# Second matmuls of one expert placed between the halves of the next expert's first ones

## The diff under test

The function `down`, which issued the second product of an expert for both halves, issues it for one half m. It is called after each half of the next step's first product, where it was called once after both. It waits for one gated half at a time.

```diff
-            def down(c, e):
+            def down(c, e, m):
                 u = c % 2
-                pe.wait_ge(act_ready, (c * E + e + 1) * 2)
-                if e == 0 and c > 1:
+                pe.wait_ge(act_ready, (c * E + e) * 2 + m + 1)
+                if e == 0 and m == 0 and c > 1:
                     pe.wait_ge(m_out, c - 1)
-                for m in range(2):
-                    ins = mm(acc[u][:], w2[:, e, m, :], act_t[e % 2][m], start=(e == 0 and m == 0), stop=False)
-                ins.then_inc(act_used, 1)
-                if e == E - 1:
+                ins = mm(acc[u][:], w2[:, e, m, :], act_t[e % 2][m], start=(e == 0 and m == 0), stop=False)
+                if m == 1:
+                    ins.then_inc(act_used, 1)
+                if m == 1 and e == E - 1:
                     pe.wait_ge(bc_in[u], (c // 2 + 1) * 16 * (E + 1))
                     mm(acc[u][:], b2, gate_t[u], start=False, stop=True).then_inc(m_ps, 1)
...
                         ins.then_inc(h_ps, 1)
-                    if before is not None:
-                        down(*before)
+                        if before is not None:
+                            down(*before, m)
                     for todo in MOE_PLACE.get(c * E + e, []):
                         side(*todo)
                     before = (c, e)
-            down(*before)
+            for m in range(2):
+                down(*before, m)
```

## What the kernel has to compute

```python
h = jnp.einsum('bsd,edf->bsef', x, W1) + b1        # D = 128, 2*DFF = 512, E = 8
a, g = jnp.split(h, 2, axis=-1)
act = jax.nn.silu(a) * g
expert_out = jnp.einsum('bsef,efd->bsed', act, W2) + b2
return jnp.einsum('bse,bsed->bsd', weights_per_expert, expert_out)
```

## The kernel as it stood

| what | value |
|---|---|
| time, median of 3 | 4484.61 us (4477.01 to 4487.39) |
| profiled execution | 4486.84 us, span 4485.1 us |
| TensorE matmuls (PE) busy | 4253.7 us, 95% |
| ScalarE (ACT) busy | 3228.2 us, 72% |
| VectorE (DVE) busy | 2053.5 us, 46% |
| GpSimd (POOL) busy | 417.6 us, 9% |

### Profiler output for the unedited kernel

How to read it: one execution, slowest core, us unless ns; L and a number is a source line. 1 busy time by engine, 2 the same in 40 slices (tenths; PEclk the granted TensorE clock), 3 DMA queues, 4 the chain that set the end, 5 groups by cost and what they waited for, 6 DMA issues and landing times. The chain is left out here.

```text
span 4485.1 us, 173534 instructions
## 1 busy us (share of the span) xinstructions
PE 4253.7 (95%) x79113; PEld 2423.8 (54%) x79160; DVE 2053.5 (46%) x4484; ACT 3228.2 (72%) x3613; POOL 417.6 (9%) x692
## 2 busy tenths in 40 slices
PE   5999999999999999999999999999999999999996
PEld 2555555555554444444555566666666665555552
DVE  4655444555446566654444443222222233454445
ACT  2787878777884333324888899999999997666660
POOL 1111111100000000000111111100101000000000
PEclk7999999999999999999999999999999999999997
DMA  5433334222232223233333344333333332222210
GB/s 133 119 113 114 98 92 122 77 76 69 76 80 41 67 59 77 60 74 73 95 113 110 109 115 116 97 93 98 94 98 98 96 102 68 65 60 57 57 46 13
DMA packets 173173, 383.31 MB, mean 85 GB/s; under 512 B 35384, under 2 KB 37450, under 8 KB 171852
## 3 DMA queue, kind: packets, MB, share of 16 engines
q1 hardware_dynamic: 132748, 255.94, 21.2%
q0 software_dynamic: 39680, 116.17, 9.9%
HBM read 251.65 MB, written 95.16 MB: 77 GB/s over the span
## 5 line engine op out<-in xcount | busy, mean ns | idle before, releaser
L1000 ACT ACTIVATE ring<-scores 128x1024 f32<-128x1024 f32 x3072 | 2890.0, 1033 | 636.8 <-PE scores L845 631.4
L845 PE MATMUL scores<-ops 96*32 96x256 bf16 (+1 forms) x49152 | 1915.8, 276 | 84.5 <-ACT ring L1000 60.1
L862 PE MATMUL acc<-ring,vop 128*32 128x256 f32 x24576 | 1880.2, 381 | 2.1 <-issue 1.9
L845 PEld LDWEIGHTS scores<-ops 96*32 96x32 bf16 (+1 forms) x49152 | 1085.5, 96 | 1191.9 <-ACT ring L1000 920.3
L862 PEld LDWEIGHTS acc<-ring,vop 128*32 128x32 f32 x24576 | 717.9, 111 | 16.8 <-issue 3.2
L1403 DVE STREAM_TRANSPOSE tq<-acc 128x512 f32<-128x512 f32 x192 | 137.4, 716 | 905.1 <-PE acc L862 834.8
L1024 ACT ACTIVATE ring<-scores,spare 128x512 f32<-128x512 f32 x256 | 175.2, 688 | 493.1 <-PE scores L654 492.9
L654 PE MATMUL scores<-att,weights 128*128 128x512 f32 x1024 | 462.3, 594 | 6.8 <-DVE ring L1486 5.9
L654 PEld LDWEIGHTS scores<-att,weights 128*128 128x128 f32 x1024 | 192.3, 190 | 249.2 <-issue 239.5
L1486 DVE SCALAR_TENSOR_TENSOR ring<-scores,spare,ring 128x512 f32<-128x512 f32 x256 | 190.1, 750 | 282.9 <-ACT ring L1024 282.6
L567 POOL DMA_DIRECT2D att<-anorm x320 | 159.4, 504 | 1306.2 <-DVE anorm L1412 1302.9
(11 more groups left out here) (273 smaller groups left out, 2491.1 us busy)
## 6 DMA issues: line engine op xcount, KB each, us to landing
ops<-qp_scratch SPq DMA_DIRECT2D x672, 128.0 KB
ops<-kp_scratch SPq DMA_DIRECT2D x480, 128.0 KB
qp_scratch<-q_parts POOLq DMA_DIRECT2D x96, 384.0 KB, 3.9
ops<-gate_scratch SPq DMA_DIRECT2D x128, 256.0 KB
val_scratch<-vst POOLq DMA_DIRECT2D x96, 256.0 KB, 4.4
vop<-val_scratch SPq DMA_DIRECT2D x48, 512.0 KB, 3.5
vop<-ktok_scratch SPq DMA_DIRECT2D x48, 512.0 KB, 4.4
att<-anorm POOLq DMA_DIRECT2D x320, 64.0 KB, 2.8
```

The costliest lines, as they stand in the source:

```text
L845: ins = pe.matmul(into[c:c + 32, j * QW:(j + 1) * QW], k_op[g][0:K, j, kt * 128 + c:kt * 128 + c + 32], q_op[g][0:K, j, qq * QW:(qq + 1) * ...
L862: ins = pe.matmul(acc[hf][32 * j:32 * j + 2 * D, lo:lo + QW], v_op[g][:, kt, j, :], ring[:, w % RINGS, j * QW:(j + 1) * QW], start=(kt == ...
L1000: act.activation(vtile[:] if item is None else ring[:, w % RINGS, :], scores[n % 2][:], ACT.Exp, scale=ROUND_SCALE[r]).then_inc(probs_read ...
```

## On the chip

New time over old: 1.0031, so close to no change.

| | before | after |
|---|---|---|
| time, median | 4484.86 us (4477.01 to 4490.69, 16 runs) | 4498.11 us (4494.51 to 4502.48, 16 runs) |
| ratio, 95% interval | | 1.0031 (1.0023 to 1.0039) |
| span of the profiled execution | 4485.1 us | 4494.4 us |
| experts' stage in that execution | 719.9 us | 735.5 us |

The last row is worked out from the traces: from the start of the first matmul of the first product to the start of the last matmul of the second. The medians grew by 13.3 us and the stage by 15.6 us. The rest of the span took 6.3 us less in this pair of traces, and nothing ties that part to the change.

The account below looks back on a forecast made before the run. The experts' stage was taken as bound by TensorE, 98.48 us busy of 100. Waits of 9.4 us, less 1.7 us hidden, plus 1 to 2 us for table loads, gave about +9 us: 4494 us, range 4483 to 4512.

Parts of the forecast that it names:

- No steady stall: Ordinary expert step: gated half ready 3.08 us on, its load due at 3.00; 0.08 us late, hidden in 0.24 us idle.
- The nearer deadline: First half's bank, read by VectorE after side work: 6.00 us of TensorE work instead of 6.85, waits up to 0.86 us longer.
- The sum of about 9 us: Experts' stage: longer load queue waits, less hidden parts, plus slots with table loads; about +9 us in all.
- Its main term: Load queue's 11 existing waits where side work is long: 0.86 us each, 9.4 us, less 1.7 us hidden by seven short ones.
- All steps with table loads of ScalarE: Slots of the experts' stage where ScalarE loads tables: may add 1 to 2 us.
- The way to "not slower": Side work slots: VectorE late from its own backlog, so waits end unmoved; time 4485 us. Within 0.2% had chance 0.43.

Follow-up runs that it names:

- the order with waits of 1.46 us: Against the kernel before: second product taken two steps late, both its matmuls still behind both first halves; 4480.85 us, ratio 0.9997.

## Looking back

### Why the prediction was right, and where it was off

**The main cause.** In the experts' stage TensorE computes an expert's first product in two halves. A step is one expert for one chunk of 512 tokens. A half may overwrite its PSUM bank when VectorE has read what the step before left there. With a matmul of the second product between the two halves, a step's second half ends 0.86 us (two loads with their matmuls of 0.43 us) later against the work that follows it. VectorE and ScalarE start their side work (layer norms, gates and the next attention's projections) only behind that half. So only 6.00 us instead of 6.86 us of TensorE work cover the time that they take for side work and for the next read. Wherever side work is long, TensorE waits up to 0.86 us more: the longest kind of wait went from 1.47 to 2.32 us. Four orders show it. With both matmuls of the second product behind both halves, two steps late, the kernel took 4480.85 us, as fast as before (4481.34 in these runs). Alternating and two steps late, it took 4495.58 us. With both between the halves, two steps late, it took 4522.97 us, and the same wait was 3.18 us. The changed kernel took 4498.11 us against 4484.86, and 4496.86 against 4481.34 when it was run again.

**No steady stall: right.** The second product reads the half that VectorE has gated, and the change makes it due much earlier. The prediction expected no loss in the ordinary step: it put the gated half 0.08 us behind the time when its load is due and inside the 0.24 us in which the load queue idles. (Its 5.14 us for the same distance before the change is one load short; counted like its 3.00 us it is 13 times 0.43, about 5.57 us. Nothing in the sum rests on it.) In these rows of the changed kernel the load starts late, and the first product's load behind the pair is on time:

```profile
1710.43 0.19 PEld L654 LDWEIGHTS scores<-att,weights 128*128 128x128 f32 x1 [0.24 <-issue]
...
1711.03 0.44 PEld L654 LDWEIGHTS acc<-ring,weights 128*128 128x128 f32 x2 [0.41 <-DVE ring L1491]
...
1711.72 0.19 PEld L654 LDWEIGHTS scores<-att,weights 128*128 128x128 f32 x1 [0.24 <-issue]
```

From 1710.43 to 1711.72 are 1.29 us, three times 0.43: nothing is lost, although the load queue idles 0.41 and not 0.24 us. The load is 0.17 us late, twice the forecast 0.08, and still moves nothing. So it is in 75 of the 104 waits of the load queue for a gated half; 25 others are the ordinary 0.24 us. Taking 34 of their 41 us away, with a second product two steps late, was worth at most 1 us of the stage.

**The nearer deadline makes each existing wait up to 0.86 us longer: right for the long ones.** The four long waits of the matmuls grew by 0.85 us each. In one of these steps VectorE's side work started 1.07 us behind the step's first matmul before the change and 1.93 us after it, 0.86 us later.

**The sum of about 9 us: right in direction, but its terms were off.** The stage grew by 15.6 us and the time by 13.3 us. That the forecast came this near is partly luck.

- Its main term took each of 11 existing waits of the load queue at 0.86 us, less 1.7 us that would stay hidden, so 7.7 us. Only the four long ones grew so, 3.4 us together. Three short ones of 0.26 us made their steps 0.45 us longer, two of 0.27 us merely stood behind side matmuls that waited themselves, and two belong to the start of the stage.
- All steps with table loads of ScalarE together were given 1 to 2 us, with no row to size it by. They took 4.4 us: five steps of 0.45 to 0.54 us, among them those three, and three of 0.66 us. Five of the eight had shown no wait before the change, so a list of existing waits isn't a list of what will wait. This error and the one before nearly cancel: 9 us were forecast for the two together, and they took 7.8.
- Two terms were missing. The deadline isn't only the bank's: side matmuls now also come 0.86 us nearer to their inputs, and those that take VectorE's squares cost 2.4 us in three steps. And the clock: after two of the waits of 2.32 us TensorE ran at half clock for some 3.4 us, 1.70 us lost each time, 3.4 us together. Both traces of the changed kernel have it behind two of the four waits, and not behind the same two, while the order with waits of 1.46 us has none in the stage. The 2 us that are left are small changes of many steps.

By the Trainium skill ("TensorE: Matmul & The Clock Gate", section "What's actually happening"), the array's clock is gated by how busy TensorE has been lately, and activity releases the throttle. The traces agree so far: in the changed kernel the waits of 2.32 us are followed by 1.2 GHz in two of four cases, and before the change those of 1.47 us in none. The length of the wait alone doesn't settle it. With both matmuls of the second product between the halves, 1.2 GHz came at three of the four waits of 3.18 us and also behind one of four waits of 1.35 us. What decides between waits of one length stays open.

**The way to "not slower": it didn't happen.** It would have needed VectorE to be late from its own backlog. The timeline shows its side work starting right behind the gating of the second half in both kernels (1608.16 and 1608.05 us), so the end of the wait is tied to that half, and the half ends 0.86 us later in its step.

### What to carry to other kernels

For two engines that hand banks back and forth, add up the work of the busier engine between the end of the last producer and the first reuse of a bank. Putting work between two producers takes that work out of this sum (6.86, 6.00 and 5.14 us here), even if the order looks more balanced and no instruction is added. A wait of a load queue is a cost only as far as the next matmuls leave their cadence; look at the distance of the starts, not at the total of the waits. When a change makes waits longer, list the steps with little slack too, and leave room for the clock: here half clock added 3.4 us to 12.2 us of other growth in the stage.

### What the runs showed of the hardware

- A weight load can come 0.17 us later than at its cadence (0.41 instead of 0.24 us idle) without moving the matmul that follows the pair: three starts still span 1.29 us.
- Waits of TensorE of 2.32 us, in a stage that is otherwise full, can be followed by about 3.4 us at half clock, which costs 1.70 us. The same wait in the same kernel did so in one trace and not in another.
- A shorter wait can be followed by it too: with both matmuls of the second product between the halves, one wait of 1.35 us with eight small matmuls behind it was, and three other waits of 1.35 us were not.
